# Splitting the steps of a decoder tail into halves and moving recurrent work off GpSimd

**Profile.** How to read it: one execution, slowest core, us unless ns; L and a number is a source line. 1 busy time by engine, 2 the same in 40 slices (tenths; PEclk the granted TensorE clock), 3 DMA queues, 4 the chain that set the end, 5 groups by cost and what they waited for, 6 DMA issues and landing times.

```text
span 427.7 us, 6448 instructions
## 1 busy us (share of the span) xinstructions
PE 386.2 (90%) x2394; PEld 239.7 (56%) x2394; DVE 287.9 (67%) x770; ACT 219.2 (51%) x289; POOL 160.4 (38%) x276
## 2 busy tenths in 40 slices
PE   7969999999999999999968999999769676999992
PEld 6645666666666566565444645664324346667462
DVE  7756668667776877678475444355189985898585
ACT  8636566555655565557324132356797560324530
POOL 5202223332333233365240104402804891487841
PEclk9969999999999999999969999999999886999998
DMA  2553654266668412100000000000000000000002
GB/s 89 154 130 82 213 167 129 104 211 154 156 153 202 157 55 57 57 0 2 2 0 1 2 2 0 0 2 0 1 2 0 1 0 0 2 1 2 0 26 74
DMA packets 16790, 25.51 MB, mean 60 GB/s; under 512 B 2379, under 2 KB 6603, under 8 KB 16760
## 3 DMA queue, kind: packets, MB, share of 16 engines
q1 hardware_dynamic: 16760, 25.10, 21.2%
HBM read 17.76 MB, written 7.34 MB: 59 GB/s over the span
## 4 chain that ended last, share of the span: by engine, by line
PE 69%; DVE 15%; ACT 5%; POOL 4%; issue 3%; DMA 2%; SPq 1%; POOLq 0%; DVEq 0%; ACTq 0%
PE ps L1381 12%; PE ps L1204 10%; PE ps L1389 10%; PE ps L1247 10%; PE ps L1224 9%; PE ps L1400 3%; DVE hid L1033 3%; PE ps L1215 2%; DVE xc L1018 2%; PE ps L1256 2%; PE ps L1232 2%; POOL rstd L407 1%; PE ps L1267 1%; DVE xc L1030 1%; PE ps L1468 1%
## 5 line engine op out<-in xcount | busy, mean ns | idle before, releaser
L586 ACT ACTIVATE probs<-ps 128x1024 f32<-128x1024 f32 x80 | 81.8, 1024 | 65.9 <-PE ps L1224 65.9
L1204 PE MATMUL ps<-km,qm 128*128 128x512 f32 (+3 forms) x256 | 70.6, 375 | 4.8 <-DMA km<-qk_stacks 4.7
L387 POOL TENSOR_SCALAR_AFFINE_SELECT probs<-probs 128x256 f32<-128x256 f32 (+1 forms) x80 | 36.2, 453 | 83.6 <-ACT probs L586 83.5
L1204 PEld LDWEIGHTS ps<-km,qm 128*128 128x128 f32 x256 | 43.2, 197 | 33.9 <-issue 19.9
L1224 PE MATMUL ps<-qm,km 128*128 128x512 f32 (+3 forms) x256 | 59.5, 344 | 1.2 <-DVE negmax L736 0.6
L730 DVE TENSOR_REDUCE negmax<-ps 128x2 f32<-128x1024 f32 x32 | 38.9, 1218 | 20.7 <-PE ps L1209 20.6
L1381 PE MATMUL ps<-tiles,rw 128*128 128x512 f32 x96 | 44.8, 606 | 5.4 <-ACT tiles L631 3.8
L1247 PE MATMUL ps<-probs,vx 128*32 128x256 f32 (+3 forms) x512 | 47.7, 445 | 0.6 <-POOL vx L375 0.4
L1389 PE MATMUL ps<-rw,hid 128*128 128x128 f32 x256 | 34.4, 295 | 6.4 <-DVE hid L1037 4.8
L1224 PEld LDWEIGHTS ps<-qm,km 128*128 128x128 f32 x256 | 38.0, 194 | 3.8 <-DVE negmax L736 1.1
L631 ACT ACTIVATE tiles<-ps 128x512 f32<-128x512 f32 x21 | 12.4, 595 | 52.0 <-PE ps L1256 52.0
(11 more groups left out here) (185 smaller groups left out, 680.6 us busy)
## 6 DMA issues: line engine op xcount, KB each, us to landing
qm<-qk_stacks SPq DMA_DIRECT2D x15, 384.0 KB
qk_stacks<-qk_hi SPq DMA_DIRECT2D x16, 256.0 KB, 4.9
tw_sb<-in_tw SPq DMA_DIRECT2D x8, 512.0 KB, 6.5
km<-qk_stacks SPq DMA_DIRECT2D x60, 48.0 KB
rw<-in_restw SPq DMA_DIRECT2D x4, 664.5 KB, 4.5
qk_stacks<-qk_lo SPq DMA_DIRECT2D x8, 256.0 KB, 5.2
xs<-in_x SPq DMA_DIRECT2D x4, 256.0 KB, 3.7
out<-tiles SPq DMA_DIRECT2D x4, 256.0 KB, 2.3
```

The lines of the kernel that those rows point to most:

```text
L387: pool.affine_select(out=v[:, :, 0:P], in_=v[:, :, 0:P], pattern=[[0, n], [1, P]], compare_op=ALU.is_ge, fill=0.0, base=0, channel_multipl ...
L586: act.activation(probs[:, G % 2, u * UNIT:(u + 1) * UNIT].rearrange("p (a n) -> p a n", a=2), bank(2 * slots["keys", G, u], 2), ACT.Exp, s ...
L1204: pe.matmul(s[:, c:c + w], qm[:, n, 0, i * P:(i + 1) * P], km[:, n * HG + j, 0:w], start=(c % 512 == 0), stop=False)
```

**Old kernel.**

| What | Value |
|---|---|
| median of three runs | 428.79 us |
| profiled execution | 429.55 us, span 427.7 us |
| TensorE matmul busy | 386.2 us, 90% |
| VectorE busy | 287.9 us, 67% |
| ScalarE busy | 219.2 us, 51% |
| GpSimd busy | 160.4 us, 38% |
| GpSimd, add one to the input gate (L472) | 4 of 1159 ns, 4.6 us |
| GpSimd, multiply it by the convolved input (L474) | 4 of 2560 ns, 10.2 us |
| VectorE, scale by beta (L1030) | 4 of 1216 ns, 4.9 us |
| ScalarE, load of a function table | 10 of 1283 ns behind 270 us |

**Reference program.**

```python
x = x + attention(layernorm(x))            # 16 heads, causal
x = x + cross_attention(layernorm(x), ctx)
x = x + mixed_experts_ffn(layernorm(x))    # gate mean -> mixed W1, W2 -> gelu MLP
x = x + hawk(layernorm(x))                 # recurrent layer
x = x + linear(layernorm(x), ctx)
x = x + layernorm_ffn(layernorm(x))        # relu MLP, then (.)*gamma + beta

def hawk(x):                               # HID = 256, GHID = 256, K = 4
    xn = rmsnorm(x, gamma1);  gate, xc = split(xn @ W_in.T)
    xc = causal_depthwise_conv(xc, conv_w) + conv_b
    forget, inp = split(xc @ W_gates.T + b_gates)
    alpha = exp(-8 * softplus(forget_base) * sigmoid(forget))
    beta = sqrt(1 - alpha**2 + 1e-6)
    h = linear_recurrence(alpha, beta * sigmoid(inp) * xc)   # along the tokens
    x = x + gelu(gate) * h @ W_out.T
    mgate, mx = split(rmsnorm(x, gamma2) @ W_grow.T)
    return x + gelu(mgate) * mx @ W_shrink.T
```

**Modification.** Six things, all behind the attention:

- Many steps become two, with places of their own (the second half is `H_OF + step`): the wide products of two of four banks each, the convolution of one chunk of channels each, the two mixed weights, the output products of two of four token tiles each.
- GpSimd's two passes over the recurrent input become one instruction on VectorE, a step ahead of the multiplication by beta.
- The normalised residual tiles `y` of the recurrent layer move from GpSimd to ScalarE, as x * rstd + shift, in a step of its own (`REC_SIDE`); GpSimd makes the small `shift` with two instructions per batch row.
- Exp and Square of the decay are steps of their own.
- On GpSimd the reciprocal roots and the sums become steps of their own.
- All four tables have new places.

The arithmetic on TensorE is the same.

```diff
-                elif n == REC_IN:
-                    pool.wait_ge(S["rec_rstd"], b + 1)
-                    for i in range(NT):
-                        last = pool.tensor_scalar(y[:, b, i, :], xs[:, b, i, :], meanvar[:, b, i, 0:1],
-                                                  rstd[:, b, i:i + 1], ALU.subtract, ALU.mult)
-                    last.then_inc(S["y_ready"], 1)
-                elif n == DECAY:
-                    pool.wait_ge(S["gates_sig"], 4 * b + 4)
-                    pool.wait_ge(S["conv_done"], b + 1)
-                    pool.tensor_scalar(rec[:, b], rec[:, b], 1.0, 1.0, ALU.add, ALU.mult).then_inc(S["sx_half"], 1)
-                    pool.wait_ge(S["sx_half"], b + 1)
-                    pool.tensor_tensor(rec[:, b], rec[:, b], xc[:, b], ALU.mult).then_inc(S["sx_done"], 1)
+                elif n == REC_VAR:
+                    norm_rstd(REC, b)
+                    pool.wait_ge(S["rec_rstd"], b + 1)
+                    pool.tensor_tensor(shift[:, b, :], meanvar[:, b, :, 0], rstd[:, b, 0:NT], ALU.mult)\
+                        .then_inc(S["rec_centre"], 1)
+                    pool.wait_ge(S["rec_centre"], b + 1)
+                    pool.tensor_scalar(shift[:, b, :], shift[:, b, :], -1.0, 0.0, ALU.mult, ALU.add)\
+                        .then_inc(S["rec_shift"], 1)
...
+                elif n == REC_SIDE:
+                    act.wait_ge(S["rec_shift"], b + 1)
+                    for i in range(NT):
+                        last = act.activation(y[:, b, i, :], xs[:, b, i, :], ACT.Identity, scale=rstd[:, b, i:i + 1],
+                                              bias=shift[:, b, i:i + 1])
+                    last.then_inc(S["y_ready"], 1)
...
+            def recurrent_input(b):
+                dve.wait_ge(S["gates_sig"], 4 * b + 4)
+                dve.wait_ge(S["conv_done"], b + 1)
+                step(dve.scalar_tensor_tensor(rec[:, b], rec[:, b], 1.0, xc[:, b], ALU.add, ALU.mult))
+                dve.wait_ge(S["beta_done"], b + 1)
+                steps_done()
+                step(dve.tensor_tensor(xc[:, b], rec[:, b], beta[:, b], ALU.mult))
 
             def recurrence(b):
-                dve.wait_ge(S["sx_done"], b + 1)
-                dve.wait_ge(S["beta_done"], b + 1)
-                step(dve.tensor_tensor(xc[:, b], rec[:, b], beta[:, b], ALU.mult))
                 steps_done()
                 for c in range(HC):
                     last = dve.tensor_tensor_scan(rec[:, b, c, :], alpha[:, b, c, :], xc[:, b, c, :],
...
                 elif n == GATES:
-                    convolve(b)
+                    convolve(b, int(later))
                 elif n == SCAN:
-                    recurrence(b)
+                    if later:
+                        recurrence(b)
+                    else:
+                        recurrent_input(b)
...
                 elif n == REC_IN:
-                    for m in range(4):
+                    for m in pair:
                         wide(m, (wr("winT")[:, m * P:(m + 1) * P], xT(b))).then_inc(S["z_psum"], 1)
...
-                REC_IN: (23, 26, 31, 32), GATES: (28, 30, 33, 35), SCAN: (34, 36, 38, 42),
-                INNER_SUM: (37, 40, 41, 47), GROW: (39, 44, 45, 50), SHRINK: (43, 48, 51, 56),
+                REC_VAR: (23, 26, 33, 37), REC_IN: (24, 27, 34, 39), GATES: (31, 35, 41, 46),
+                H_OF + GATES: (32, 36, 42, 48), SCAN: (38, 44, 49, 54), H_OF + SCAN: (40, 45, 51, 57),
+                INNER_SUM: (43, 50, 52, 60), GROW: (47, 53, 55, 63), SHRINK: (56, 58, 64, 69),
...
-                REC_IN: (15, 17, 23, 27), GATES: (18, 20, 28, 31), DECAY: (19, 22, 29, 32),
-                SCAN: (25, 26, 30, 33), T_OF + GROW: (34, 36, 38, 41), GROW: (35, 37, 39, 42),
+                T_OF + REC_IN: (16, 22, 28, 36), REC_IN: (17, 24, 31, 39), REC_SIDE: (18, 21, 43, 49),
+                H_OF + REC_IN: (20, 25, 34, 42), GATES: (26, 33, 41, 48), H_OF + GATES: (27, 35, 44, 51),
+                DECAY: (29, 37, 45, 52), H_OF + DECAY: (30, 38, 46, 53), SCAN: (32, 40, 47, 54),
```

More of the change, by code:

```diff
@@ L145, in decoder_kernel @@
         rstd = sb("rstd", [P, B, 2 * NT])
+        shift = sb("shift", [P, B, NT])
         gw2_wide = sb("gw2_wide", [P, NE, 32])
@@ L394, in norm_rstd @@
                     pool.wait_ge(S["att_var"], b + 1)
+                elif k == REC:
+                    pool.wait_ge(SB["ln_rstd"][b], REC + 1)
                 else:
@@ L450, in pool_step @@
             def pool_step(n, b):
+                later = n >= H_OF
+                if later:
+                    n -= H_OF
                 if n == SUM:
@@ L458, in pool_step @@
                     norm_rstd(FFN, b)
+                elif n == REC_VAR and not later:
+                    pool.wait_ge(SB["ln_var"][b], REC)
+                    pool.tensor_tensor(rstd[:, b, NT:2 * NT], meanvar[:, b, :, 1], halfpow[:, 0:NT], ALU.pow)\
+                        .then_inc(SB["ln_rstd"][b], 1)
                 elif n == REC_VAR:
                     norm_rstd(REC, b)
-                elif n == REC_IN:
                     pool.wait_ge(S["rec_rstd"], b + 1)
-                    for i in range(NT):
-                        last = pool.tensor_scalar(y[:, b, i, :], xs[:, b, i, :], meanvar[:, b, i, 0:1],
-                                                  rstd[:, b, i:i + 1], ALU.subtract, ALU.mult)
-                    last.then_inc(S["y_ready"], 1)
-                elif n == DECAY:
-                    pool.wait_ge(S["gates_sig"], 4 * b + 4)
-                    pool.wait_ge(S["conv_done"], b + 1)
-                    pool.tensor_scalar(rec[:, b], rec[:, b], 1.0, 1.0, ALU.add, ALU.mult).then_inc(S["sx_half"], 1)
-                    pool.wait_ge(S["sx_half"], b + 1)
-                    pool.tensor_tensor(rec[:, b], rec[:, b], xc[:, b], ALU.mult).then_inc(S["sx_done"], 1)
+                    pool.tensor_tensor(shift[:, b, :], meanvar[:, b, :, 0], rstd[:, b, 0:NT], ALU.mult)\
[3 more added lines that the diff above has]
+                        .then_inc(S["rec_shift"], 1)
+                elif n == INNER_SUM and not later:
+                    norm_rstd(RMS, b)
                 elif n == INNER_SUM:
-                    norm_rstd(RMS, b)
                     pool.wait_ge(S["hx_done"], b + 1)
                     pool.tensor_tensor(side[:, b], xs[:, b], y[:, b], ALU.add).then_inc(S["hx_side"], 1)
+                elif n == XA2_VAR and not later:
+                    norm_rstd(XA2, b)
                 elif n == XA2_VAR:
-                    norm_rstd(XA2, b)
                     pool.wait_ge(S["p2_ready"], 1)
@@ L488, in pool_step @@
                     norm_rstd(EXPERT, b)
-                elif n == EXPERT_IN:
+                elif n == EXPERT_IN and not later:
                     pool.wait_ge(SB["ln_norm"][b], NT * (EXPERT + 1))
@@ L493, in pool_step @@
                     last.then_inc(S["b2_side"], 1)
+                elif n == EXPERT_IN:
                     pool.wait_ge(SB["res_done"][b], 4)
@@ L633, in scalar_step @@
             def scalar_step(n, b):
+                later = n >= H_OF
+                pair = (2, 3) if later else (0, 1)
+                if later:
+                    n -= H_OF
                 if n >= T_OF:
@@ L644, in scalar_step @@
                 elif n == HIDDEN:
-                    act.wait_ge(S["mb1_done"], b + 1)
-                    for f in range(FC):
+                    if not later:
+                        act.wait_ge(S["mb1_done"], b + 1)
+                    for f in pair:
                         act.wait_ge(S["u_psum"], b * FC + f + 1)
@@ L649, in scalar_step @@
                            .then_inc(S["u_ready"], 1)
-                elif n == REC_IN:
+                elif n == REC_IN and not later:
                     for c in range(HC):
@@ L659, in scalar_step @@
                 elif n == GATES:
-                    if b == 0:
+                    if b == 0 and not later:
                         act.wait_ge(S["dve_const"], REC_CONST)
-                    for m in range(4):
+                    for m in pair:
                         act.wait_ge(S["gates_psum"], 4 * b + m + 1)
@@ L666, in scalar_step @@
                                        bias=hbg[:, m:m + 1]).then_inc(S["gates_sig"], 1)
-                elif n == DECAY:
+                elif n == DECAY and not later:
                     act.wait_ge(S["gates_sig"], 4 * b + 4)
@@ L672, in scalar_step @@
                     last.then_inc(S["alpha_done"], 1)
+                elif n == DECAY:
                     act.wait_ge(S["alpha_done"], b + 1)
@@ L1010, in mixed_outputs, with convolve @@
                 dve.tensor_tensor(mw2(b), bank(3), wr("W2T"), ALU.add).then_inc(S["mix2_done"], 1)
[L1013 to L1025, removed]
+            def convolve(b, c):
+                steps_done()
+                dve.wait_ge(S["conv0"], HC * b + c + 1)
+                for k in range(1, KCONV):
+                    last = dve.scalar_tensor_tensor(
```

(89 more changed lines are left out.)

32 lines of the change are left out of this document (12 added, 20 removed).

**Effect.** New time over old: 0.9617, so faster.

The kernel after took 413.57 us (median of four runs, 409.80 to 414.55) beside 428.75 us before: a ratio of 0.9617, with a 95% interval of 0.9541 to 0.9692. That is 15.2 us faster. The profiled execution of after took 409.80 us, span 408.1 us; it was the fastest of the four, so differences between its trace and that of before (427.7 us) come out about 4 us larger than those of the medians.

The account below looks back on a forecast made before the run. Behind the attention TensorE was taken to set the pace, except in the recurrent layer, where VectorE is the limit. Gains of 6.5 (hole), 4 (scans) and 3 (waits, clock), less 5 on VectorE, gave 8.5 us: 420.3 us, range 411 to 428.

Parts of the forecast that it names:

- The hole on VectorE: Recurrent layer: moving row 0's recurrence ahead of row 2's convolution fills VectorE's 11.9 us wait, returning 5 to 8 us, summed as 6.5.
- The scans: VectorE's eight scans in the recurrent layer: with GpSimd losing its large passes, they can give back about 4 us.
- The price on VectorE: Recurrent layer: four new VectorE passes of 1024 columns, estimated 1.5 us each, 6 us; 5 us subtracted in the sum.
- ScalarE as the new limit: Recurrent layer: ScalarE's added tiles and more table loads could make it the limit and delay beta products: then about 433 us.
- Other waits and the clock: Behind the attention: other waits and TensorE's granted clock were counted as a gain of 3 us.
- My bound of about 20 us: Behind the attention: TensorE's idle time and low clock leave about 20 us to win in all.

**Why the prediction was right in direction and half the size.**

**Main cause.** The kernel became 15.2 us faster (428.75 to 413.57 us) because TensorE, which has the same 984 products behind the attention in both kernels, stands idle less there and is granted more of its clock. That took the new order of the steps and the halves together; the moves between engines are not what made it. The rows by stretch show it for the two profiled executions, from the last exponential of the attention to the first scan, from there to the start of the last pair of scans, and from there to the end. The first number is the length and the second TensorE's busy time; the one behind the five engines is the granted clock, as a share of the upper of its two levels (2.4 GHz). Before:

```profile
201.87:317.60 115.73, 103.44 (x549) 56.70 (x548) 56.22 (x200) 51.84 (x74) 30.31 (x38) 0.97 0.00 1
317.60:351.97 34.37, 28.16 (x95) 15.25 (x93) 32.11 (x49) 23.43 (x29) 23.70 (x17) 0.90 0.00 1
351.97:427.70 75.73, 61.59 (x340) 44.20 (x340) 56.08 (x200) 21.03 (x33) 39.36 (x76) 0.93 0.05 15
```

After:

```profile
203.44:301.70 98.26, 93.96 (x530) 52.73 (x529) 53.00 (x195) 49.93 (x75) 18.12 (x30) 1.00 0.00 1
301.70:343.29 41.59, 35.87 (x123) 19.28 (x123) 37.14 (x69) 36.22 (x49) 13.11 (x10) 0.96 0.00 1
343.29:408.10 64.81, 55.27 (x331) 40.30 (x329) 52.39 (x192) 19.80 (x32) 37.03 (x74) 0.97 0.06 17
```

TensorE's idle time falls from 32.6 to 19.6 us, and the time of the same products from 193.2 to 185.1 us: 21.1 us in these two executions, of which the medians keep 15.2 us. With both moves undone in the new order the kernel took 412.6 us, and with both moves alone in the old order 428.0 us beside 427.3 us. With all halves joined, the new order took 435.9 us, more than the kernel before. The halves in the old order were not run, so it is not shown that they do nothing by themselves.

Two parts were priced by taking them back one at a time. With the halves of the recurrent layer joined the kernel took 421.8 us, 8.3 us more. With the feed-forward work of the late rows put back ahead of the recurrent layer it took 418.3 us, 4.7 us more. Such prices need not add up to the 15.2 us: from the halves of the recurrent layer joined to all halves joined it is another 14.1 us (421.8 to 435.9 us), roughly, for the two edits place the joined steps differently. How the gain splits between the halves of the several layers and the order stays open.

**The hole on VectorE, forecast at 6.5 us.** VectorE was busy 5.8 us of the 20 us from 290 us on. I read this as a wait of 11.9 us for ScalarE before the convolutions of the later rows, and reasoned that a recurrence placed ahead of them fills the hole and gives its time back. The reading was wrong: the 11.9 us are three waits, of which only one of 6.2 us lies in that stretch, and ahead of it VectorE waits longer for GpSimd's reciprocal root, as its timeline before shows:

```profile
304.44 1.11 DVE L810 TENSOR_SCALAR tiles<-xs,meanvar,rstd 128x128 f32<-128x128 f32 x4 [9.64 <-POOL rstd L402]
311.76 4.67 DVE L1018 SCALAR_TENSOR_TENSOR xc<-ps,rw,xc 128x511 f32<-128x511 f32 x6 [6.21 <-ACT xc L657]
```

With both moves alone the wait for GpSimd was gone, but one of 15.9 us for ScalarE stood there, and nothing was gained. VectorE did become busy for 13.3 us of the 20 us. But the step that failed is that filling VectorE's hole is what gives time back. With the early recurrences in the old order, with whole steps, the kernel took 430.7 us beside 430.8 us, for VectorE then waited 9.4 us for row 0's square root. With the feed-forward work put back ahead, VectorE waited 13.3 us before row 0's convolution and 7.2 us before its multiplication by beta, and still 10.5 us of the gain were left. What came back is TensorE's time, above. Whether the early place on VectorE is needed the runs don't settle: with it taken back, and all other orders kept, the kernel took 437.8 us, a figure that holds TensorE's wait of 16.5 us for steps that its own order has ahead.

**The scans, forecast to give back 4 us.** They became 4.0 us shorter, 13.3 to 9.3 us in all, but no run shows that this made the kernel faster, and the reason given, that GpSimd loses its passes, was not needed. With the passes put back on GpSimd in the new order each pair of scans still took 2.33 us. With the passes taken from it in the old order the second pair fell from 5.17 to 2.34 us, two others took 3.29 us, and the kernel's time stayed. What slows a scan is what GpSimd does at that moment. Before, the second scan of the second pair ran beside a GpSimd product of 1024 columns, as the timelines of the two engines show:

```profile
328.80 3.31 DVE L1033 TENSOR_TENSOR_SCAN hid<-hid,xc 128x512 f32<-128x512 f32 x1
327.89 3.14 POOL L474 TENSOR_TENSOR hid<-hid,xc 128x1024 f32<-128x1024 f32 x1
```

The product ended at 331.03 us, and the scan 1.1 us later, about the time of one undisturbed scan (1.2 us). The Trainium skill, page "SBUF — State Buffer", section "SBUF: two separate sides", says that a VectorE instruction with two SBUF inputs and a GpSimd instruction that reads SBUF need the same pair of ports, and that the one that starts first holds it for its whole length. The trace agrees, by these two rows.

**The price on VectorE, forecast at 5 to 6 us.** The four new passes took 4.8 us (1212 ns each), so the size was about right. I counted it fully against the gain. No run takes these passes away alone; with both moves undone, which takes them from VectorE and gives GpSimd its passes back, the kernel took 412.6 us beside 413.6 us.

**ScalarE as the new limit, the way in which it could have ended slower.** It got 6.6 us of tiles, which I had bounded by 9.5 us, and 12 table loads of 1283 ns behind 270 us instead of 10. It is busy for 18.4 us of the 20 us from 290 us on, but TensorE's wait for its gates fell from 5.3 us to 0.8 us. That what ScalarE does first is now what is needed first fits this; it was not tested alone.

**Other waits and the clock, forecast at 3 us.** This was the term mis-sized most. TensorE's idle time from 290 to 360 us fell by 10.2 us (17.7 to 7.5 us), and its granted clock from 310 to 360 us rose from 0.89 to 0.97 of the upper level. I had read VectorE's and ScalarE's new places, and had not priced the halves and TensorE's new order at all, which is where both priced parts lie. My bound of about 20 us for all that TensorE's gaps and clock could return did hold for the medians (15.2 us).

That the time fell inside the range is in part luck. The hole and the scans made up 10.5 of the 13.5 us that the sum counts as gains, and no run shows that either gave back its size; the term that carried the gain stood at 3 us.

**What to carry to other kernels.**

Where several batch rows go through one chain of dependent steps on in-order engines, find when the first row enters the chain and how far apart the rows follow: work of late rows from the layer before is filler for the chain's gaps, not something to be done first (4.7 us here by the medians). If two halves of a step share their buffers, part them and put another row's half between (8.3 us here, with other halves of the same layer). The orders of the engines are one schedule: early recurrences set into the old orders with whole steps gained nothing, and taking them back on one engine alone in the new order cost 24 us. And a hole on an engine is not yet time to win: one variant kept 10.5 us of the gain although VectorE waited 13.3 us and 7.2 us in it.

**What the runs showed that I had not expected.**

Taking 24.9 us of work off GpSimd (160.4 to 135.5 us busy) showed no gain in the medians, in either order (428.0 beside 427.3 us in the old one, 413.6 beside 412.6 us in the new one); a few us in the new order are not excluded. And the new order is fragile: with all halves joined at their first place it took 435.9 us, more than the kernel before with its whole steps in its own order.

The Trainium skill, page "ScalarE: Activation LUTs", section "What ACT_TABLE_LOAD costs", gives 1283 ns for a load and about 1380 ns more for a drain at each switch of tables. The 1283 ns are those of this trace. The drain is not: on the chain of the kernel after a load lies between two functions with 0.01 to 0.02 us of issue on either side, so here a switch cost 1.3 us.

```profile
308.16 1.06 ACT tiles L682
309.22 0.02 issue
309.23 1.28 ACT L659
310.52 0.01 issue
310.53 1.09 ACT gate_g L659 x2
```
